# Gated recurrence on eight cores: x's first chunk moved to ScalarE's DMA queue, and one v step moved ahead of one U_lo step

### What is the reference?

```python
# x: (128 sequences, 64 steps, 256), cond: (128, 256), all weights 256 x 256
vz, vr, vh = cond @ C_z + b_z, cond @ C_r + b_r, cond @ C + b
xz, xr, xh = x @ W_z, x @ W_r, x @ W            # for all steps at once

def step(h, xs):
    xzt, xrt, xht = xs
    z = sigmoid(xzt + h @ U_z + vz)
    r = sigmoid(xrt + h @ U_r + vr)
    hh = tanh(xht + (r * h) @ U + vh)
    h_new = (1.0 - z) * h + z * hh
    return h_new, h_new

out = x + scan(step, h0=0, xs)                   # 64 steps, one after the other
```

### Which lines change?

The load of x's first chunk leaves the sync engine's queue, where it was the sixth load, and becomes the first instruction of ScalarE, ahead of its table load. On VectorE, the two instructions that make `v` of z and hh run ahead of the low part of hh's `U`, and no longer behind it.

```diff
@@ block.sync
             sp.dma_start(c_z_row[:], c_z).then_inc(c_loaded[Z], 16)
             sp.dma_start(c_of[H], c_all[1]).then_inc(c_loaded[H], 16)
-            sp.dma_start(chunk_of(x_sb, 0), x[0]).then_inc(x_loaded[0], 16)
             sp.dma_start(c_of[R], c_all[0]).then_inc(c_loaded[R], 16)
             for g in SEEDING:
                 sp.dma_start(w_raw[:, g], w_all[g]).then_inc(w_loaded[g], 16)
@@ block.scalar
+            act.dma_start(chunk_of(x_sb, 0), x[0]).then_inc(x_loaded[0], 16)
             nc.scalar.preload_act_table(ACT.Sigmoid)
 
             act.wait_ge(scales_ready, 3)
@@ block.vector
             dve.wait_ge(scales_ready, 3)
             scaled(u_hi, u_raw, OF_U, R, u_hi_ready)
-            for g in (R, Z, H):
+            for g in (R, Z):
                 low_of_u(g)
             make_v(slice(Z, H + 1), v_zh_ps, 2)
+            low_of_u(H)
             dve.wait_ge(x_hi_ready, part_count(0))
             low_of_x(0, CHUNK)
             make_v(slice(R, R + 1), v_ps[R][:, :, 0], 3)
```

### Where does the old version spend its time?

How to read it: one execution, slowest core, us unless ns; L and a number is a source line. 1 busy time by engine, 2 the same in 40 slices (tenths; PEclk the granted TensorE clock), 3 DMA queues, 4 the chain that set the end, 5 groups by cost and what they waited for, 6 DMA issues and landing times.

```text
span 134.6 us, 6863 instructions; the slowest of 8 cores (132.9 to 134.6 us)
## 1 busy us (share of the span) xinstructions
PE 125.7 (93%) x2737; PEld 103.4 (77%) x2737; DVE 117.4 (87%) x805; ACT 95.3 (71%) x493; POOL 2.9 (2%) x10
## 2 busy tenths in 40 slices
PE   7968999999999999999999999999999888889981
PEld 2445888888888888888888788888988777777771
DVE  0367848899999899998999989999899999899993
ACT  3024938877777888877777888877778777777761
POOL 8000000000000000000000000000000000000000
PEclk9999999999999999999999999999999999999999
DMA  3999400000000020000000110000000200000100
GB/s 108 199 264 291 157 5 0 10 0 5 5 0 7 0 83 5 2 7 5 0 5 0 53 37 2 5 5 0 7 5 0 79 4 7 7 0 5 63 0 20
DMA packets 2767, 4.90 MB, mean 36 GB/s; under 512 B 560, under 2 KB 688, under 8 KB 2736
## 3 DMA queue, kind: packets, MB, share of 16 engines
q1 hardware_dynamic: 2736, 4.48, 11.6%
HBM read 3.43 MB, written 1.05 MB: 33 GB/s over the span
## 4 chain that ended last, share of the span: by engine, by line
DVE 60%; PE 23%; DMA 7%; ACT 4%; issue 2%; SPq 2%
DVE row L729 10%; DVE frames L723 9%; PE pre L371 9%; DVE rh_row L729 8%; DMA c_raw<-c 7%; PE pre L418 6%; DVE terms L723 5%; DVE y_sb L747 5%; DVE q_guess L723 4%; DVE rh_terms L805 4%; DVE minus_s L739 3%; PE pre L360 3%; DVE h_wide L723 3%; DVE minus_s_guess L739 3%; DVE q L723 3%; DVE x_lo L705 2%
## 5 line engine op out<-in xcount | busy, mean ns | idle before, releaser
L371 PE MATMUL pre<-frames,u_lo 128*128 128x48 f16 x756 | 46.0, 184 | 3.2 <-ACT hh_guess L542 3.2
L371 PE MATMUL pre<-frames,u_hi 128*128 128x48 f16 x756 | 45.2, 183 | 0.3 <-DVE frames L723 0.3
L371 PEld LDWEIGHTS pre<-frames,u_lo 128*128 128x128 f16 x756 | 32.1, 96 | 10.3 <-ACT hh_guess L542 9.2
L371 PEld LDWEIGHTS pre<-frames,u_hi 128*128 128x128 f16 x756 | 32.0, 96 | 3.7 <-issue 0.4
L729 DVE TENSOR_TENSOR_SCAN row<-factors,terms 128x64 f16<-128x64 f32 x62 | 18.1, 292 | 2.4 <-ACT terms L634 0.3
L729 DVE TENSOR_TENSOR_SCAN rh_row<-h_wide,rh_terms 128x64 f16<-128x64 f32 x63 | 18.4, 292 | 2.0 <-ACT rh_terms L606 1.7
L606 ACT ACTIVATE rh_terms<-pre 128x32 f32<-128x32 f32 x63 | 12.5, 199 | 9.5 <-PE pre L360 2.0
L640 ACT ACTIVATE r_guess<-r_ps 128x32 f32<-128x32 f32 x62 | 12.3, 198 | 9.1 <-PE r_ps L396 2.1
L429 PE MATMUL pre<-const-float32-0.0 128*128 128x512 f16 x48 | 15.9, 427 | 0.8 <-PEq L860 0.8
L634 ACT ACTIVATE terms<-pre 128x32 f32<-128x32 f32 x64 | 12.9, 202 | 4.8 <-PE pre L418 0.9
L360 PE MATMUL pre<-row,u_hi 128*128 128x16 f16 x252 | 16.2, 172 | 0.0
(11 more groups left out here) (67 smaller groups left out, 224.2 us busy)
## 6 DMA issues: line engine op xcount, KB each, us to landing
x_sb<-x_t SPq DMA_DIRECT2D x4, 256.0 KB, 9.7
u_raw<-u SPq DMA_DIRECT2D x3, 256.0 KB, 3.9
w_raw<-w SPq DMA_DIRECT2D x3, 256.0 KB, 9.9
out<-y_sb SPq DMA_DIRECT2D x3, 256.0 KB, 2.5
c_raw<-c SPq DMA_DIRECT2D x2, 256.0 KB, 8.4
c_z_row<-c_z SPq DMA_DIRECT2D x1, 275.0 KB, 5.7
out<-y_sb SPq DMA_DIRECT2D x1, 192.0 KB, 2.2
out<-y_sb SPq DMA_DIRECT2D x1, 48.0 KB, 1.5
```

The lines of the kernel that those rows point to most:

```text
L371: mm = nc.tensor.matmul(out_wide, weights[:, g, k, m * P:(m + 1) * P], framed[name][:, k, part], start=False, stop=False, skip_group_check ...
```

### What were the times without the change?

| what | value |
|---|---|
| median of 3 runs | 135.89 us |
| the profiled execution's own time | 136.39 us |
| its span (slowest core, core 3) | 134.6 us |
| spans of the 8 cores | 132.9 to 134.6 us |
| TensorE busy (matmuls) | 125.7 us, 93% |
| VectorE busy | 117.4 us, 87% |
| ScalarE busy | 95.3 us, 71% |
| DMA, mean over the span | 36 GB/s |
| granted TensorE clock, by core | 0.993 to 1.000 |

### What did the forecast say?

The prediction took the start-up as bound by the loads of C_r and W_z. W_z's high part done near 13.8 us, not 14.47, gave 0.3 to 0.6 us at the projection, all reaching the end: 135.4 us (134.8 to 136.1).

### What happened to the run time?

Run time went up by 2.2%.

The changed kernel takes 139.25 us (median of 4 runs, 137.97 to 140.43), the kernel before beside it 135.76 us (135.52 to 136.24). By the medians that is 3.5 us or 2.6% more. The ratio is 1.0221, with a 95% interval of 1.013 to 1.0312: slower, by 1.3 to 3.1%. Every ratio with an interval is taken over fast executions alone, which leaves out the one of 140.43 us here and understates a change that makes slow ones more frequent, so the medians stand beside it. The time follows the slowest of eight cores, and in each of the four executions one core or more shows a mean granted clock of 0.987 or less, so the ratio contains that. The profiled execution took 138.71 us; its spans and clocks are these.

A forecast was written before the change was run, and what follows sets the result against it.

The forecast's parts named there:

- The kernel is bound by its loads here, through C_r and W_z: Start-up: C_r lands at 13.05 us, W_z's high part ends at 14.47; the change helps only as far as both land earlier.
- some 0.7 us to spare: Start-up, path of scales and v: about 0.7 us more of spare time to absorb a later U.
- C_r and W_z land up to 0.85 us earlier, as a second queue fills the hole between 5 and 6 us: Start-up DMA: filling the hole (share 0.45, 41 GB/s) could land C_r and W_z 0.5 to 0.85 us earlier.
- U lands up to 0.85 us later: Start-up loads: x's 256 KB ahead of U delays U, and so scales and v, by up to 0.85 us.
- U 2.5 us later on the slower side, 136.8 us: Start-up: queues share unevenly, scales and v limit, projection starts about 0.9 us later; slower by over 0.5% had chance 0.08.
- The v order's gain: VectorE in the start-up: v no longer waits for the low part of hh's U, 0.69 us.

### Why was the prediction wrong?

The prediction was 135.4 us (134.8 to 136.1), most likely no real change; the changed kernel takes 139.25 us against 135.76, by the medians 3.5 us or 2.6% more.

**Main cause.** x's first chunk now shares the DMA engines with U from the start. U lands later, and TensorE waits idle for it ahead of the matmul that spreads U's largest element (the u_max matmul). Two things come of that. All of TensorE's work from there to x's projection starts later; and behind the idle time the granted clock of at least one of the eight cores falls to half, and the slowest core sets the time. On the slowest core of the profiled execution, core 7, the u_max matmul starts at 9.76 us instead of 7.68 (2.08 us), and the stream from there to the projection takes 7.39 us instead of an undisturbed 5.75 (1.64 us), at a clock of 0.50. Of the kernel before, 0.53 us of waits in that stream go away (13.96 - 7.68 - 5.75). 2.08 + 1.64 - 0.53 = 3.19 us, and the projection does begin at 17.15 us instead of 13.96.

For the kernel as a whole the fallen clock is the larger part. With x's load moved alone, the three executions in which no core's clock fell took 136.32 to 136.65 us, about 0.7 us more than the median of the kernel before without a fall (135.75 us); the eight with a fall took 138.07 to 142.29 us, their median 2.9 us more again. With the v order moved alone the kernel took 135.70 us.

**"The kernel is bound by its loads here, through C_r and W_z": true on one core only, and the first step that failed.** The prediction read the chain of core 3, the slowest one, where the matmuls of `cond @ C_r` do wait for the load of C_r. That wait was only 0.49 us. Right behind the u_max matmul TensorE has 5.75 us of work of its own in program order (the matmuls of `cond @ C` and fillers, matmuls of zeros that only keep it busy). The chain of core 1 in the kernel before shows it without a wait:

```profile
7.29 0.38 PE r_ps L453 x2
...
13.04 4.37 PE pre L418 x36
```

It gave the other engines' path, the copies of v into PSUM and the high part of W_z, some 0.7 us to spare and took it as the path of U; TensorE's stream has no slack but its own waits for loads. Where it had none, a later U reached the projection nearly one to one (core 4: u_max 0.92 us later, projection 0.90); on cores 0 and 3 the waits for C_z and C_r took up most of it (u_max 0.79 and 0.80 us later, projection 0.10 and 0.08). The chains of cores 1, 2, 4 and 6 of the kernel before run through U and not through C_r, those of cores 0 and 7 through C_z, and that of core 5 stays on TensorE.

**"C_r and W_z land up to 0.85 us earlier, as a second queue fills the hole between 5 and 6 us": right, and worth almost nothing.** In the profiled executions C_r lands 0.5 to 2.2 us earlier on every core (1.2 us in the mean; on core 3 at 10.9 instead of 13.0 us), and W_z 0.0 to 2.2 us earlier. On core 7 the window from 5 to 6 us does fill, from 23 to 176 GB/s, and from 2 to 9 us the core moves 1680 KB instead of 1517. (The prediction counts seven loads ahead of C_r; there are six, before and after.) But of the eight cores only core 3 waited for C_r. There the stream from the u_max matmul to the projection did get 0.72 us shorter (6.47 to 5.75), and a u_max matmul 0.80 us later took that away again. What x now passes, U above all, pays for it. The Trainium skill, page "DMA: Bandwidth & Descriptors", section "Issuing engines are not separate DMA queues", says that loads of the scalar, sync and gpsimd engines run on the same 16 DMA engines and interleave. The trace agrees: the reduction over U_r and U_z starts at 4.88 to 7.15 us instead of 4.17 to 5.13.

**"U lands up to 0.85 us later": right in the mean, wrong where it counts.** The u_max matmul starts 0.69 us later on the mean of the cores (8.41 against 7.72 us), but 2.08 us later on core 7. The cores differ more with the change (7.65 to 9.76 us) than before (7.24 to 8.38), and the time is that of the worst one. A sum from one core's rows is at best a mean; the metric is a maximum over eight.

**"U 2.5 us later on the slower side, 136.8 us": the right kind of path, and the second step that failed, the larger one.** The sum had U's delay but no term for the granted clock; it stood at nothing without a reason. The idle time ahead of the u_max matmul stood already in the trace of before (1.31 us on core 3, 1.13 on core 6), and a later U made it longer on four of the eight (1.26 to 1.99 us on cores 0, 3, 4 and 7). Executions of the load alone without a fallen clock did end just below that estimate, 136.3 to 136.7 us, and so already above the predicted range; with a fallen clock they took 138 us and more.

**The v order's gain: none.** It was to make up for a late U by 0.69 us on the path of the copies of v. With the v order moved alone the ratio is 0.9982 (0.9946 to 1.0019).

**How sure the clock's part is.** With x's load ahead of U, and TensorE kept busy by 24 fillers until U was there, no clock fell in 6 executions; with 10 or 16 fillers one fell in 15 of 19. So the fall comes of TensorE's idle time and not of the moved load as such. The Trainium skill, page "TensorE: Matmul & The Clock Gate", section "Part 1: The HAM clock gate (the "warmup" mystery)", says that a monitor sets the clock by how busy the engine has been lately, and that its periods aren't aligned to the start of the kernel. The first agrees with these counts. The second would fit that in the same profiled execution a gap of 1.99 us on core 3 left the clock at 1.000 and one of 1.89 us on core 7 was followed by a fall; no run here shows that it is the reason. Two things stay open, as those executions left no trace: why 16 fillers didn't suffice in three of four (the waits for C behind the u_max matmul remain in that kernel and are gone with 24), and where the clock fell in the two executions of the changed kernel whose slowest cores, at a mean clock of 0.970 and 0.971, took 138.6 and 138.0 us and so lost more than core 7 of the profiled one (0.986, 136.9 us).

### What carries over to other kernels?

Before a load is moved ahead of others, find what the first use of each delayed load releases, on every core and on every engine; an in-order engine with a long run of its own work behind that wait has no slack, even when the slowest core's chain goes elsewhere. Where fillers keep TensorE busy until some data lands, they are cut to the time of that landing: move the landing and the clock can fall, and on eight cores the chance of one falling counts, not that of a typical core. A load on a second DMA queue comes earlier at the cost of what it passes (here U), even when loads behind it (here C_r and W_z) gain, so put on it only what is needed first.

### What did the runs show of the hardware?

- A gap of about 2 us in TensorE's work is a lottery. Ahead of the u_max matmul gaps of 1.93, 1.99 and 2.21 us passed without a fall, while 1.89 and 2.67 us were followed by one, each at a clock of 0.50 for some 3 us. With x's load issued only behind U, a gap of 2.79 us ahead of the projection passed on core 4, while one of 2.40 us on core 5 was followed by a fall. A fall on one core cost 1.64 us in the profiled execution of the changed kernel; all executions with a fallen core took at least 137.70 us.
- The kernel before already had a fallen core in 5 of 26 executions, with no change to any load.
- A load put on ScalarE's empty queue did not overtake what the sync engine's queue had in line: issued at 7.5 us on core 3 it took 8.03 us to land (7.2 to 9.0 over the eight cores), about as long as loads on the long queue (medians of 7.7 to 9.9 us for the W and x loads over the cores of the kernel before).
- Issued at the start beside U_r, the 256 KB of x took 3.5 to 5.9 us to land over the cores, and on core 7, where it took 5.9, U_r and U_z were there only at 7.15 us.
